# A graph attention layer and a product-key memory attention: the graph stage in blocks of 256 nodes, placed beside the units of tiles 0 to 11

### What is the reference?

```python
# graph layer, on layernorm(x)
h = (x @ W).reshape(n, 4, 32)
e = src[:, :, None] + dst.T[None, :, :]          # src, dst: h times the two halves of a
e = jnp.where(e > 0, e, ALPHA * e)
e = jnp.where(adj[:, None, :] > 0, e, NEG_INF)
out = jnp.einsum('nhm,mhd->nhd', softmax(e), h)
x = x + layernorm(out) * gamma + beta
# memory attention, on layernorm(x)
kv_scores, indices = _pk(x, Wq_pk, pk_keys)      # top 16 of 128 in two halves, top 16 of their sums
k = jnp.einsum('bnhk,bnhkd->bnhd', kv_scores, keys_table[ind])
v = jnp.einsum('bnhk,bnhkd->bnhd', kv_scores, values_table[ind])
sim = jnp.where(causal, jnp.einsum('bihd,bjhd->bhij', q, k), neg)
out = jnp.einsum('bhij,bjhd->bhid', softmax(sim), v)
x = x + out.transpose(0, 2, 1, 3).reshape(b, n, 1024) @ Wo
```

### What was edited?

The graph stage takes its targets in 13 blocks of 256 nodes. Each block has two passes over the 26 source tiles, one for each two heads; a step is one source tile of a pass and makes two gates. Masks and their negatives come from ScalarE (Relu, then Sign). In the matmuls the gate is now the stationary operand and the split values are the moving one, so the sums land with nodes on the partitions. The first block is made ahead of the units. The other 24 passes (624 steps) are dealt out over the first 90 units: three units a pass for six passes, then four.

The units of tiles 0 to 11 (96 of them) run in block order, tiles 2b and 2b+1 of all eight heads, then those of block b+1. Their keys and values are stored to DRAM and loaded again when their head has its next turn. The units of tiles 12 to 25 follow head by head, 14 to a head. Early units use two row buffers, late ones three.

The core of the diff; removed lines are shown where the prediction speaks of them.

```diff
+EARLY = 12
+SHORT_PASSES = 6
...
+    early_units = [(h, t) for b in range(TA // 2) for h in range(NH) for t in (2 * b, 2 * b + 1)]
...
+    NB = T // 2
+    NPASS = 2 * NB
+    STEPS = NPASS * T
+    slot_end = []
+    for p in range(2, NPASS):
+        n = 3 if p - 2 < SHORT_PASSES else 4
+        slot_end += [p * T + (T * (k + 1) + n - 1) // n for k in range(n)]
+    GSLOTS = len(slot_end)
@@ sync: adjacency blocks, keys and values through DRAM
+            def load_pair(q):
+                p, i = divmod(q, PAIRS)
+                if q >= RA:
+                    sp.wait_ge(mask_ready, q - RA + 1)
+                src = adj_t[2 * i * P:(2 * i + 2) * P, (p // 2) * W2:(p // 2 + 1) * W2].rearrange("(m p) n -> p m n", p=P)
+                sp.dma_start(adj_pair[:, q % RA, :, :], src).then_inc(pair_in[q % RA], 16)
+            def store_early(u):
+                n = unit(u)
+                sp.wait_ge(qk_ready, 2 * (u + 2))
+                sp.wait_ge(kv_staged, 2 * (u + 2))
+                cols = slice(n.t * P, (n.t + 2) * P)
+                sp.dma_start(spill[n.h, :, :, cols], kv_early[:, n.e, :, cols]).then_inc(stored[n.h], 16)
+            def load_early(h, blocks, users):
+                sp.wait_ge(o_ps, users)
+                sp.wait_ge(stored[h], blocks * 16)
+                sp.wait_ge(stored[(h - 2) % NH], blocks * 16)
+                cols = slice(0, blocks * 2 * P)
+                sp.dma_start(kv_early[:, h % 2, :, cols], spill[h, :, :, cols]).then_inc(early_in[h % 2], 16)
+            def early_slots(graph):
+                for v in range(0, UA + 1):
+                    if v % 2 == 0:
+                        if v >= 2:
+                            store_early(v - 2)
+                        if v + 2 < UA and unit(v + 2).t >= 2:
+                            load_early(unit(v + 2).h, unit(v + 2).t // 2, v)
+                        if v + 2 >= UA:
+                            load_early(v + 2 - UA if v + 2 == UA else 1, TA // 2, v)
+                    if graph:
+                        for q in range(masks_done(v), masks_done(v + 1)):
+                            load_pair(q)
@@ gpsimd: masks removed, gathers for all units
-            def mask_blocks(q, w):
...
-                    nc.gpsimd.tensor_scalar(masks[:, m % RM, 0, 0:w], src, 0.0, None, ALU.is_gt).then_inc(mask_ready, 1)
...
+            for u in range(UA + PER):
+                gather(unit(u))
+            with pool.Fori(1, NH // 2) as j:
+                for k in range(PER):
+                    gather(late_unit(j, k))
@@ tensor
-            def on_all_partitions(first, k):
-                for hd in range(GH):
-                    for c in range(CH):
-                        f = first + hd * CH + c
-                        room(f)
-                        pe.matmul(ps[:, f % 8, 0:chunk(c)], a_bc[:, k, hd, :], kT[:, c * 512:c * 512 + chunk(c)],
-                                  start=True, stop=True).then_inc(filled, 1)
-            on_all_partitions(F_D, 0)
...
+            def source_terms(p):
+                b, hp = divmod(p, 2)
+                if p:
+                    pe.wait_ge(gate_ready, p * T)
+                for hh in range(2):
+                    wa = w_ext[:, P + 2 * hp + hh:P + 2 * hp + hh + 1].to_broadcast([P, P])
+                    mm = pe.matmul(ps[:, B_SBC, hh * W2:(hh + 1) * W2], wa, xT[:, b * W2:(b + 1) * W2], start=True, stop=True)
+                mm.then_inc(sbc_ps, 1)
+            def graph_step(s):
+                p, m = divmod(s, T)
+                hp = p % 2
+                q = s // 2
+                pe.wait_ge(gate_ready, s + 1)
+                if m == 0 and p:
+                    pe.wait_ge(mix_read, p)
+                for nt in range(2):
+                    for hh in range(2):
+                        at = (m * GH + 2 * hp + hh) * HC
+                        pe.matmul(ps[:, B_G[nt], hh * HC:(hh + 1) * HC], gates[:, s % RG, hh, nt * P:(nt + 1) * P],
+                                  split_flat[:, at:at + HC], start=(m == 0 and hh == 0), stop=False)
+                    mm = pe.matmul(ps[:, B_G[nt], 0:2 * HC].rearrange("p (h k n) -> p h k n", h=2, k=2)[:, :, 1, :],
+                                   masks[:, q % RM, 0, m % 2, nt * P:(nt + 1) * P],
+                                   split_sb[:, m, 2 * hp:2 * hp + 2, 1, :, :].rearrange("p h s n -> p h (s n)"),
+                                   start=False, stop=(m == T - 1))
+                mm.then_inc(step_done, 1)
+                if m == T - 1 and p + 1 < NPASS:
+                    source_terms(p + 1)
+            def x3_turn(b, u):
+                pe.wait_ge(x3_ready, b + 1)
+                if u is not None:
+                    pe.wait_ge(kv_staged, 2 * u + 2)
+                for j in range(2):
+                    mm = pe.transpose(ps[:, B_KV, W2 + j * P:W2 + (j + 1) * P], x3[:, j, :], ident[:])
+                mm.then_inc(x3_ps, 1)
...
+            def early_slot(v, graph):
+                n, before, nxt, ahead = unit(v), unit(v - 1), unit(v + 1), unit(v + AHEAD)
+                steps = steps_of(v) if graph else ()
+                first, second = steps[:(len(steps) + 1) // 2], steps[(len(steps) + 1) // 2:]
+                turned = block_at(v - 3) if graph else None
+                if turned is not None:
+                    x3_turn(turned, v)
+                pe.wait_ge(qk_ready, 2 * v + 2)
+                if n.t >= 2 and n.t % 2 == 0:
+                    pe.wait_ge(early_in[n.e], ((n.t // 2 - 1) * (NH // 2) + n.h // 2 + 1) * 16)
+                for c in range(chunks[n.t]):
+                    if c:
+                        pe.wait_ge(s_read, n.g + c)
+                    elif v:
+                        pe.wait_ge(pt_ready, n.g)
+                    logits(n, c)
+                    if c == 0 and before is not None:
+                        out_part(before)
+                scores(ahead)
+                for s in first:
+                    graph_step(s)
+                if turned is not None:
+                    pe.wait_ge(x3T_act, turned + 1)
+                sum_rows(nxt)
+                queries_keys(nxt)
+                nch = chunks[n.t]
+                for c in range(nch):
+                    if c:
+                        pe.wait_ge(pt_ready, n.g + c)
+                    turn(n, c)
+                    for s in second[c * len(second) // nch:(c + 1) * len(second) // nch]:
+                        graph_step(s)
+                    if c == 0:
+                        pe.wait_ge(kv_staged, 2 * v + 2)
+                    mm = weigh(n, c, before)
+                mm.then_inc(o_ps, 1)
...
+                source_terms(0)
+                pe.wait_ge(split_ready, 1)
+                for s in range(2 * T):
+                    graph_step(s)
+                x3_turn(0, None)
+                pe.wait_ge(x3T_act, 1)
+                early_part(True)
@@ scalar
+            def positive(q):
+                act.wait_ge(pair_in[q % RA], (q // RA + 1) * 16)
+                nc.scalar.activation(adj_pair[:, q % RA, :, :], adj_pair[:, q % RA, :, :], ACT.Relu).then_inc(relu_done, 1)
+            def mask_pairs(first, last):
+                if first < last:
+                    positive(first)
+                for q in range(first, last):
+                    if q + 1 < last:
+                        positive(q + 1)
+                    act.wait_ge(relu_done, q + 1)
+                    if q >= RM:
+                        act.wait_ge(step_done, 2 * (q - RM) + 2)
+                    nc.scalar.activation(masks[:, q % RM, 0, :, :], adj_pair[:, q % RA, :, :], ACT.Sign)
+                    nc.scalar.activation(masks[:, q % RM, 1, :, :], adj_pair[:, q % RA, :, :], ACT.Sign,
+                                         scale=-1.0).then_inc(mask_ready, 1)
...
+                if early_masks is not None:
+                    mask_pairs(*early_masks)
...
+                if late_masks is not None:
+                    mask_pairs(*late_masks)
@@ vector
+            def gate(s):
+                p, m = divmod(s, T)
+                hp = p % 2
+                q = s // 2
+                if m == 0:
+                    dve.wait_ge(sbc_ps, p + 1)
+                dve.wait_ge(mask_ready, q + 1)
+                if s >= RG:
+                    dve.wait_ge(step_done, s - RG + 1)
+                for hh in range(2):
+                    ins = nc.vector.scalar_tensor_tensor(
+                        out=gates[:, s % RG, hh, :], in0=ps[:, B_SBC, hh * W2:(hh + 1) * W2],
+                        scalar=neg_d[:, m, 2 * hp + hh:2 * hp + hh + 1], in1=masks[:, q % RM, 1, m % 2, :],
+                        op0=ALU.is_gt, op1=ALU.mult)
+                ins.then_inc(gate_ready, 1)
...
+            def collect_pass(p):
+                hp = p % 2
+                dve.wait_ge(step_done, (p + 1) * T)
+                for nt in range(2):
+                    src = ps[:, B_G[nt], 0:2 * HC].rearrange("p (g s n) -> p g n s", g=4, s=3)
```

(322 more changed lines are left out.)

882 lines of the change are left out of this document (372 added, 510 removed).

### What did one profiled run look like?

The page is one execution under the profiler, slowest core; times in us unless marked ns, Lnnn a source line. Parts: engine busy times, 40 slices in busy tenths (PEclk is TensorE's granted clock), DMA queues, the critical chain, the costliest instruction groups (busy, mean ns, idle before and its releaser), DMA issues.

```text
span 5054.3 us, 69422 instructions
## 1 busy us (share of the span) xinstructions
PE 4190.4 (83%) x21014; PEld 3193.8 (63%) x21014; DVE 3677.8 (73%) x11931; ACT 1392.9 (28%) x4071; POOL 3472.1 (69%) x3526
## 2 busy tenths in 40 slices
PE   4799982779967997799878987898789878996798
PEld 3455561567756776677656765676567656775676
DVE  5898887777776777677767776777677766776773
ACT  1121120123422342234223322233123312331233
POOL 0455443777777777777777777777777777777774
PEclk8899895899988998899989998999899989998999
DMA  1222211333333333333333333333333333333332
GB/s 36 79 79 71 66 57 42 105 105 105 106 105 106 106 106 106 106 106 106 106 106 106 106 106 106 106 106 106 105 106 106 107 105 106 106 106 106 106 106 75
DMA packets 189549, 491.63 MB, mean 97 GB/s; under 512 B 55008, under 2 KB 62048, under 8 KB 188896
## 3 DMA queue, kind: packets, MB, share of 16 engines
q0 software_dynamic: 159744, 436.42, 30.1%
q1 hardware_dynamic: 29408, 50.54, 3.3%
HBM read 485.04 MB, written 1.70 MB: 96 GB/s over the span
## 4 chain that ended last, share of the span: by engine, by line
POOL 46%; PE 21%; issue 17%; DVE 13%; ACT 1%; DMA 0%; POOLq 0%; DVEq 0%; SPq 0%
POOL big L435 46%; PE ps L620 8%; DVE h_sb L987 7%; PE ps L685 4%; PE ps L655 4%; PE ps L536 2%; PE ps L669 1%; DVE big L1156 1%; PE ps L523 1%; ACT big L821 1%; PE ps L525 0%; PE ps L527 0%; PE ps L498 0%; PE ps L638 0%; DVE xT L976 0%
## 5 line engine op out<-in xcount | busy, mean ns | idle before, releaser
L435 POOL DMA_INDIRECT big<-kv_table,row_no x3328 | 3152.0, 947 | 1096.9 <-issue 1010.6
L620 PE MATMUL ps<-big 128*128 128x256 f32 x6656 | 1685.9, 417 | 512.8 <-DMA big<-kv_table,row_no 368.8
L620 PEld LDWEIGHTS ps<-big 128*128 128x128 f32 x6656 | 1396.7, 212 | 792.9 <-issue 507.1
L1175 DVE TENSOR_SCALAR_CACHE_REDUCE z_sb<-ps 128x512 f32<-128x512 f32 x576 | 398.3, 691 | 882.2 <-PE ps L655 882.2
L685 PE MATMUL ps<-big,v_sb 128*128 128x128 f32 x5616 | 747.3, 279 | 70.8 <-ACT big L821 50.6
L813 ACT ACTIVATE z_sb<-z_sb,nmax 128x512 f32<-128x512 f32 (+3 forms) x784 | 521.2, 666 | 850.4 <-DVE nmax L1189 850.4
L685 PEld LDWEIGHTS ps<-big,v_sb 128*128 128x128 f32 x5616 | 676.9, 192 | 119.0 <-ACT big L821 91.6
L655 PE MATMUL ps<-kT,big 128*128 128x512 f32 (+3 forms) x1568 | 700.0, 560 | 17.3 <-issue 16.8
L413 POOL TENSOR_SCALAR big<-xT 128x512 bf16<-128x512 f32 (+1 forms) x182 | 317.5, 1748 | 345.1 <-PE ps L527 293.8
L987 DVE SCALAR_TENSOR_TENSOR h_sb<-big,hit 128x512 bf16<-128x512 bf16 (+2 forms) x728 | 507.4, 772 | 24.4 <-ACT big L749 16.4
L821 ACT COPY big<-ps 128x512 f32<-128x512 f32 (+3 forms) x784 | 407.6, 543 | 339.6 <-PE ps L669 338.3
(11 more groups left out here) (156 smaller groups left out, 3847.1 us busy)
## 6 DMA issues: line engine op xcount, KB each, us to landing
big<-kv_table,row_no POOLq DMA_INDIRECT x3328
xT<-adj_cols SPq DMA_DIRECT2D x78, 512.0 KB, 3.7
xT<-adj_cols SPq DMA_DIRECT2D x13, 256.0 KB, 2.8
xres<-x_rows SPq DMA_DIRECT2D x1, 1664.0 KB, 6.7
out_rows<-xres SPq DMA_DIRECT2D x1, 1664.0 KB, 7.3
big<-a_bcast SPq DMA_DIRECT2D x1, 512.0 KB, 6.5
big<-wqpk_t SPq DMA_DIRECT2D x1, 512.0 KB, 9.0
big<-pk_t SPq DMA_DIRECT2D x1, 512.0 KB, 11.1
```

The costliest lines, as they stand in the source:

```text
L435: nc.gpsimd.indirect_dma_start(rows_sb[:, b, k, :], None, kv_table[:, :], bass.IndirectOffsetOnAxis(ap=row_no[:, t % RC, k:k + 1], axis=0) ...
L620: mm = pe.matmul(ps[:, B_KV, 0:256], diag[:, t % 2, k, :], rows_sb[:, row_buf[t], k, :], start=(k == 0), stop=(k == TOPK - 1))
L1175: nc.vector.tensor_scalar(prob[:, c * 512:c * 512 + w], ps[:, B_S + g % 2, 0:w], SCALE, None, ALU.mult, ALU.max, accum_out=smax[:, c:c + 1 ...
```

### What were the times without the change?

| | before |
|---|---|
| median of 3 runs (lowest to highest) | 5050.23 us (5049.43 to 5050.89) |
| the profiled execution: its time, its span | 5056.14 us, 5054.3 us |
| PE busy | 4190.4 us (83%) |
| DVE busy | 3677.8 us (73%) |
| ACT busy | 1392.9 us (28%) |
| POOL busy | 3472.1 us (69%) |
| mean granted TensorE clock | 0.918 of full |
| chain that ended last | POOL 46%, PE 21%, issue 17%, DVE 13% |
| gathers (L435) | 3328, 947 ns each, 1096.9 us idle before them |
| gates of the graph stage (L987) | 728, 772 ns each |
| HBM read, written | 485.04 MB, 1.70 MB |

### What was expected?

VectorE was taken to bound the 90 graph slots at 24 us, GpSimd the other 118 units at 20.05: 234 + 90 x 24 + 118 x 20.05 = 4760 us, with 10 for friction 4770; range 4660 to 4900.

### Faster or slower?

Faster: a run takes 5.2% less time than it did.

| | before | after |
|---|---|---|
| median of 4 runs (lowest to highest) | 5049.83 us (5045.98 to 5050.89) | 4788.55 us (4785.34 to 4790.8) |
| ratio after to before | | 0.9483, 95% interval 0.9467 to 0.95 |
| profiled span | 5054.3 us | 4789.0 us |

The account below looks back on a forecast made before the run.

Parts of the forecast that it names:

- The start: Prologue and first block: first attention unit at 234 us, from gates near 105 us, x3 at 172 us, 62 us more.
- first gates at 105 us: End of the prologue: gates begin near 105 us instead of 141, without the 24.04 us broadcast and 12.3 us load and mask.
- 67 us for a block: Block 0 ahead of the units: 52 us for 52 steps of two gates, 15 us for sums and norms.
- 62 us to the first unit: Between x3 at 172 us and the first unit at 234 us: 62 us, as before the change.
- Slots with graph steps: The 90 unit slots holding 624 graph steps: 24 us each, set by VectorE, more than GpSimd's 20.
- about then too: TensorE in a graph slot: waits for half the gates before row sums, so ends about when VectorE does, at 24 us.
- The 0.503 us of the forecast: Price of one gate on VectorE, used for block 0's 52 steps of two gates, 52 us.
- the way to a slower kernel: Graph slots: gates, row sums, second steps, value products run serially through VectorE and TensorE; 28 us a slot, 5120 us; slower 0.04.
- The other 118 units: Units without graph steps: stay at 20.05 us each, since GpSimd's pace did not depend on the tile.

### Why the time came out as forecast, and which step of the forecast was wrong

The time fell from 5050 to 4789 us because the gathers, which GpSimd issues at a pace of 20 us a unit, start after 256 nodes of the graph stage and no longer after all of it. The first unit came at 218.3 us and not at 884.9. With all 13 blocks made ahead of the units the kernel took 5302.2 us, more than before the change, so the gain is the overlap and not a cheaper graph stage (standing alone, the new stage took 73 us a block, paced by loads of the adjacency; even at the 65 us of its first block it would not have come under 5050). The forecast was 4770 us, 19 below the measured time.

- **The start, forecast at 234 us, came at 218.** The terms were first gates at 105 us, 67 us for a block, and 62 us to the first unit. The first gate began at 90.5 us, the block's transposes at 155.6 (65.1 us), and the unit came 62.7 us after that. So the prologue was sized 14.5 us too long. The 67 us for the block came out by luck in part. They held 52 us of gates one after another on VectorE, and the gates did span 52.3 us, but kept VectorE busy for 41.8 of them: the chain there went through loads of the adjacency (2.7 to 4.6 us each) and the masks made from them.
- **Slots with graph steps, forecast at 24.0 us each, took 24.41.** That is 37 us over 90 slots. With the steps left out they took 20.33 us and the kernel 4422.9 us, so the steps cost 4.08 us a slot, 367 us.
- **The step that failed is the reason given for the 24 us.** The forecast added up VectorE's work (14.0 us for the unit, 7.0 of gates, 2 of sums, 1 of waits) and took it as the limit of every slot, with TensorE ending "about then too". Two errors in it cancelled.
  - *The work was sized 3 us too large.* In the windows from 300 to 2300 us VectorE was busy for 1637 us of 2000, so 20.0 us of a slot of 24.41, not 23. The unit's part was 13.4 us (1317 us of 2000 in slots of 20.33, in the kernel without steps). Gates were 5.5 us: 1352 of them kept VectorE busy for 538.1 us, 0.398 each, for they overlap at their ends. The 0.503 us of the forecast was the length of one gate; the row of the kernel before that it was read from has 95 of them in 40.7 us, 0.428 each. Some 1.1 us are left for the sums. With these sizes the forecast's sum gives 21 us a slot.
  - *The chain through both engines had no term in the sum.* Slots took 22.00 us in the first 32, with VectorE 91% busy, and then 24.23 and 27.57 us, with fewer steps in them and VectorE 81% and 74% busy. There a slot is a chain: logits and their maxima by turns through one PSUM bank, the diagonal, the gates, and only then TensorE's 7.5 us of row sums. With the same work on VectorE but TensorE's steps put behind its row sums, the kernel took 4655.3 us, 133 less. With 2.1 us more work on VectorE in each slot it took 4876.4 us, 88 more and not the 191 of a limit by its work; the first 32 slots grew by 1.71 us each, the others by 0.60 and 0.50.
  - The forecast had this chain, at 28 us, only as the way to a slower kernel, and the last 26 slots did take 27.57. That the average came out at 24 is luck: the work was taken too large by nearly what the chain added.
- **The other 118 units, forecast at 20.05 us, took 20.12.** 14 late tiles to a head suit GpSimd's pace as 26 did, though just: from 3500 to 4300 us TensorE is busy 777 of 800 us.
- **What the chain does to the clock.** TensorE's waits of 4.5 and 4.4 us for gates, in two slots one after the other, went with a granted clock of 0.50, the 1.2 GHz level, from 2337 to 2340 us and from 2363 to 2367 us. Two graph matmuls took 0.33 us there, where they took 0.17 us at 2320 us, at granted clock 1.00. The Trainium skill, TensorE: Matmul & The Clock Gate, section "HAM oscillation — how this bites in real kernels", describes bursts of matmuls that start cold after each wait, there a wait for DMA. The trace agrees for the second of these bursts; the first began at full clock (0.96 from 2335 to 2337 us) and fell to 0.50 soon after. What this costs in all was not measured.
- **Still open:** how much of the 27.57 us is the single PSUM bank for logits and turned probabilities. It was not varied while steps ran beside it. Without steps the early slots take 20.33 us, near GpSimd's pace, so it hardly shows there.

### What carries over to other kernels?

Work put beside a stage that another engine paces is free only while every slot, as a chain and not as a sum of busy times, stays under that engine's pace. Follow one slot through all engines and ask what stands between a wait and the next long stretch of each. Here three to five short graph steps ahead of 7.5 us of row sums tied TensorE to VectorE's gates, and moving them behind the sums gave half as much again as the change itself (133 us beside 261). Do this for the longest unit too, since a chain grows with each chunk that goes through a single buffer (1.9 us a chunk here).

Take the price of an operation that repeats from busy time over count and not from its mean length: a gate was 0.475 us long, but 1352 of them took 538.1 us, 0.398 each. And check each term against its own trace even where the total comes out: here a sum 3 us too large stood in for a chain that had no price in it.

### What was not expected of the hardware?

- With the steps behind the row sums, TensorE waited up to 10.1 us at a time for VectorE, and its clock was at half when it mattered: from 2206 to 2213 us the granted clock was 0.50, and a pair of logit matmuls on the chain took 2.09 us instead of 1.14.
- A 256-wide gate with its first operand in PSUM took 475 ns, and with that operand in SBUF 503 ns.
- GpSimd's gathers took 948 ns each, against 947 before, although DMA moved 144 to 151 GB/s from 300 to 1700 us where it had moved 106 beside the units before. In all it moved 592 MB in place of 492.
